# Attention and gated feed-forward on one core: a maxima lead of 13 steps, output tiles in three fp16 products, inputs a pair ahead

**Profile.** One profiled execution on the slowest core, in us unless ns is written; L12 is line 12 of the kernel. 1 busy time (PEld: TensorE's weight loads), 2 busy tenths in 40 slices (PEclk: granted clock), 3 DMA queues, 4 the chain that ended last, 5 costly groups with the idle time before them and its releaser, 6 DMA issues.

```text
span 865.9 us, 19347 instructions
## 1 busy us (share of the span) xinstructions
PE 826.8 (95%) x7456; PEld 320.8 (37%) x7456; DVE 758.0 (88%) x936; ACT 688.0 (79%) x1271; POOL 185.9 (21%) x411
## 2 busy tenths in 40 slices
PE   4898999999999999999999999999999999999988
PEld 2455555555423223233333333333333333333334
DVE  5897888888799999999999999999999999999802
ACT  4455455343699999999999999999999999999973
POOL 3533344335201000001211111111211111111210
PEclk9999999999999999999999999999999999999999
DMA  9112110111211111111112222211111222211222
GB/s 304 62 50 78 58 47 18 36 49 52 67 29 28 31 31 41 32 35 29 42 47 54 59 60 53 52 47 46 48 52 50 60 59 52 52 46 48 77 68 88
DMA packets 63615, 48.49 MB, mean 56 GB/s; under 512 B 23308, under 2 KB 53836, under 8 KB 63524
## 3 DMA queue, kind: packets, MB, share of 16 engines
q1 hardware_dynamic: 63524, 47.26, 19.5%
HBM read 28.57 MB, written 16.90 MB: 53 GB/s over the span
## 4 chain that ended last, share of the span: by engine, by line
PE 71%; DVE 15%; DMA 3%; SPq 2%; issue 2%; ACT 2%; POOL 2%; DVEq 0%; ACTq 0%; POOLq 0%
PE ps L726 24%; PE ps L743 13%; DVE negmax L1114 12%; PE ps L708 11%; PE ps L590 8%; PE ps L618 4%; PE ps L751 3%; DMA qs<-mrows 2%; DMA mrows<-mparts 2%; ACT arena L951 2%; PE ps L567 1%; PE ps L568 1%; PE ps L569 1%; PE ps L607 1%; PE ps L650 1%
## 5 line engine op out<-in xcount | busy, mean ns | idle before, releaser
L1114 DVE TENSOR_REDUCE negmax<-ps 128x2 f32<-128x1024 f32 x512 | 589.9, 1212 | 23.8 <-PE ps L743 19.6
L951 ACT ACTIVATE arena<-ps 128x512 f32<-128x512 f32 x1024 | 557.7, 595 | 45.9 <-PE ps L708 27.8
L726 PE MATMUL ps<-arena 128*32 128x256 f32 x4072 | 326.5, 392 | 2.2 <-issue 2.0
L708 PE MATMUL ps<-qs,ks 51*128 51x512 f16 x1024 | 197.8, 382 | 9.6 <-DMA qs<-mrows 6.0
L743 PE MATMUL ps<-ks,qs 48*128 48x512 f16 x976 | 190.1, 386 | 0.0
L726 PEld LDWEIGHTS ps<-arena 128*32 128x32 f32 x4072 | 80.3, 108 | 123.5 <-issue 118.8
L743 PEld LDWEIGHTS ps<-ks,qs 48*128 48x128 f16 x976 | 46.6, 92 | 198.9 <-DVE negmax L1114 109.9
L890 ACT ACTIVATE side<-ps 128x512 f32<-128x512 f32 x48 | 28.6, 597 | 93.6 <-PE ps L590 93.6
L590 PE MATMUL ps<-arena,side 128*128 128x512 f16 x384 | 89.0, 380 | 0.7 <-DVE side L1048 0.5
L708 PEld LDWEIGHTS ps<-qs,ks 51*128 51x128 f16 x1024 | 49.8, 92 | 89.5 <-ACT arena L951 45.1
L1252 POOL TENSOR_TENSOR side<-side 128x512 f16<-128x512 f32 x48 | 55.9, 1165 | 60.3 <-ACT side L896 59.6
(11 more groups left out here) (98 smaller groups left out, 500.8 us busy)
## 6 DMA issues: line engine op xcount, KB each, us to landing
parts_d<-arena SPq DMA_DIRECT2D x64, 128.0 KB
x_all<-x_dram SPq DMA_DIRECT2D x8, 512.0 KB, 8.9
qs<-parts_d SPq DMA_DIRECT2D x64, 64.0 KB, 2.0
ks<-parts_d SPq DMA_DIRECT2D x64, 64.0 KB, 1.9
o_d<-arena SPq DMA_DIRECT2D x124, 32.0 KB
arena<-o_d SPq DMA_DIRECT2D x24, 128.0 KB
arena<-inv_d SPq DMA_DIRECT2D x48, 64.0 KB
out_dram<-arena SPq DMA_DIRECT2D x24, 128.0 KB, 1.8
```

The source lines that it names most:

```text
L708: mm = pe.matmul(ps[:, score_bank(place(p, kt, 2 * half + a)), :], ks[ring][top:top + ROWS, kt * P:(kt + 1) * P], qs[ring][top:top + ROWS, ...
L726: mm = pe.matmul(ps[32 * j:32 * j + 32, 7, cols], vstage[pl % 2][:, j % 2, kt, :], probs[PER_STEP * (kt % PBUF) + j][:, cols], start=(kt = ...
L951: act.activation(probs[PER_STEP * (kt % PBUF) + j], ps[:, score_bank(place(p, kt, j)), :], ACT.Exp).then_inc(exp_done, 1)
L1114: dve.tensor_reduce(negmax[pl % 2][:, h, :, kt], ps[:, bank:bank + 2, :], AX.X, ALU.max, negate=True).then_inc(max_done, 1)
```

**Timings so far.**

| What | Value |
|---|---|
| Median of three runs | 870.56 us (867.51 to 870.87) |
| Profiled execution, its own time | 867.68 us |
| Its span | 865.9 us |
| TensorE busy | 826.8 us, 95% |
| TensorE weight loads busy | 320.8 us, 37% |
| VectorE busy | 758.0 us, 88% |
| ScalarE busy | 688.0 us, 79% |
| GpSimd busy | 185.9 us, 21% |
| Mean granted TensorE clock | 0.997 of full speed |
| Reductions of line 1114, 512 of them | 589.9 us busy, mean 1212 ns |
| Output tile products of line 751, 96 records | 27.1 us busy, mean 405 ns |

**Computes.**

```python
xn = layernorm(x)                                   # (4, 1024, 256)
q, kv = split_heads(xn @ Wq), split_heads(xn @ Wkv) # 64 heads of (1024, 16)
q, kv = rotary(q), rotary(kv)                       # kv also serves as the values
att = softmax(q * 16**-0.5 @ kv.T)                  # (64, 1024, 1024)
attn_out = join_heads(att @ kv) @ Wout + bout
gate, up = xn @ (w_gate/127).T, xn @ (w_up/127).T   # hidden 768
out = x + attn_out + (silu(gate) * up) @ (w_down/127).T
```

**Patch.**

- The lead of the maxima goes from 12 to 13 steps, so 26 reductions are done in the front stage; the two more fall in its last chunk, one before and one after the turn of q and k.
- The output tiles of the loop (all but the last two) are made as three fp16 products: high by high, high by low, low by high. GpSimd splits the divided tile in two more passes, and once, at pair 2, the output weights, scaled to a fixed top that is found with a reduction on VectorE and a sum over the partitions on TensorE. ScalarE scales the tile back in its copy.
- A tile's inputs are loaded one pair earlier, after the store of the previous pair's output, and the copy of that output on ScalarE comes after the fourth exponential and not after the third in the pairs with a tile.
- The second scaling of the rotary tables is done by ScalarE in place of VectorE. ScalarE's second copy of the turned x, and the low parts of x, of the projection weights, and the moments on VectorE have new places in their chunks.
- The scale between values and weights is put in the output weights by ScalarE, in place of the ones beside the values.

```diff
@@ -54,7 +54,7 @@
 W_TOP = 4096.0
 M_UNIT = (2.0 ** 15, 2.0 ** 5, 1.0)
 MAXES = 2 * BT
-LEAD = 12
+LEAD = 13
 INV_AT = 4
 COPY_O_AT = 1
 TILE_SLOT = 3
@@ -79,7 +79,7 @@
 GATE_BANKS = (6, 0)
 LEAD_BANK = 2
 LEAD_FROM = CPB
-UNITS = 2 * LEAD // (NCHUNK - LEAD_FROM)
+UNITS = KH - 2
 
 
 def build(nc, x, w_q, w_kv, w_out, b_out, w_gate, w_up, w_down, rope, ident, out):
@@ -116,6 +116,10 @@
         wo = sb("wo", [P, HG, DIM], F32)
         bias = sb("bias", [P, DIM], F32)
         wlast = sb("wlast", [P, DIM], F32)
+        wo_hi = sb("wo_hi", [P, HG, DIM], FP16)
+        wo_lo = sb("wo_lo", [P, HG, DIM], FP16)
+        wo_max = sb("wo_max", [P, 2], F32)
+        wo_unit = sb("wo_unit", [P, 2], F32)
 
         x_all = sb("x_all", [P, BATCH * BT, DIM], F32)
         v_all = sb("v_all", [P, BATCH * BT, DIM], F32)
@@ -155,6 +159,8 @@
         qk = carve(CT * 2 * DIM, F32, "p (t n) -> p t n", t=CT)
         front_room = used[0]
         parts = [carve(NPART * CHUNK // 2, FP16, "p (s n) -> p s n", s=NPART) for _ in range(4)]
+        atile_hi = [carve(HG * P // 2, FP16, "p (g n) -> p g n", g=HG) for _ in range(2)]
+        atile_lo = [carve(HG * P // 2, FP16, "p (g n) -> p g n", g=HG) for _ in range(2)]
         assert used[0] <= arena.shape[1]
         used[0] = 0
         wg = carve(KD * HIDDEN // 2, FP16, "p (k n) -> p k n", side, k=KD)
@@ -186,7 +192,9 @@
         otile = [carve(HG * P, F32, "p (g n) -> p g n", g=HG) for _ in range(2)]
         itile = [carve(HG * P, F32, "p (g n) -> p g n", g=HG) for _ in range(2)]
         atile = [carve(HG * P, F32, "p (g n) -> p g n", g=HG) for _ in range(2)]
+        first_res = used[0]
         res = [carve(DIM, F32) for _ in range(2)]
+        whole = arena[:, first_res:first_res + HG * DIM].rearrange("p (g n) -> p g n", g=HG)
         assert used[0] <= front_room
 
         used[0] = 0
...
@@ -318,7 +333,7 @@
         def lead_units(c):
 
             n = max(c - LEAD_FROM, 0) * UNITS
-            return range(n, n + UNITS) if c >= LEAD_FROM else range(0)
+            return range(n, n + UNITS if c + 1 < NCHUNK else 2 * LEAD) if c >= LEAD_FROM else range(0)
 
         def with_tile(p):
             return p >= LAG
...
@@ -465,50 +480,45 @@
                     sp.dma_start(ilast[k][0:rows, g, :], src.unsqueeze(1).to_broadcast((rows // DH, DH, CHUNK))
                                  ).then_inc(landed, 16)
 
-            def slot(p, j, load, rows, tiles):
-
-                for b, t, n, k in tiles:
-                    sp.wait_ge(divided, CREDIT + n - 1)
-                    if n is tiles[0][2]:
-
-                        m = (j + 1) % 2
-                        sp.wait_ge(inv_stored[m], 16 * QH * ((p - 3 - m) // 2 + 1))
-                    load_tile(b, t, k)
+            def tile_of(n):
+                return n // BT, n % BT, n, n % 2
+
+            def load_next(p):
+
+                n = p + 1 - LAG
+                for q in (p - 3, p - 2):
+                    sp.wait_ge(inv_stored[q % 2], 16 * QH * (q // 2 + 1))
+                sp.wait_ge(divided, CREDIT + n - 1)
+                load_tile(*tile_of(n)[0:2], n % 2)
+
+            def slot(p, j, load, rows):
+
+                n = p - LAG
                 if p == PAIRS - 2:
                     sp.wait_ge(inv_stored[0], 16 * QH * (PAIRS - RING) // 2)
                     load_last(0, front_in)
                 if load:
-                    if not isinstance(p, int) or p >= 2:
+                    if p >= 2:
                         sp.wait_ge(scores_done, QH * STEPS * (p - 1))
                     load_pair(p + 2, (j + 2) % RING)
-                if not isinstance(p, int) or p >= 1:
+                if p >= 1:
                     store_o(p - 1, j - 1)
+                if n + 1 >= 0:
+                    load_next(p)
                 if rows:
                     turn_rows(p + 1, j + 1)
-                if not isinstance(p, int) or p >= 1:
+                if p >= 1:
                     store_inv(p - 1, j - 1)
-                for b, t, n, k in tiles:
-                    store_res(b, t, n, k)
+                if n >= 0:
+                    store_res(*tile_of(n))
                 if rows:
                     load_mrows(p + 1, j + 1)
 
-            for p in range(FIRST_SLOT):
-                slot(p, p, True, True, [])
-            for i in range(TILES_FROM):
-                for j in range(FIRST_SLOT, FIRST_SLOT + RING):
-                    slot(i * RING + j, j, True, True, [])
-            for i in range(TURNS - TILES_FROM):
-                for j in range(RING):
-                    tile = (i // 2, i % 2 * RING + j, i * RING + j, j % 2)
-                    slot(i * RING + LAG + j, LAG + j, True, True, [tile])
-            def tile_of(n):
-                return n // BT, n % BT, n, n % 2
-
+            for p in range(PAIRS - 2):
+                slot(p, p, True, True)
             p = PAIRS - 2
-            slot(p, p, False, True, [tile_of(p - LAG)])
+            slot(p, p, False, True)
             p = PAIRS - 1
-            sp.wait_ge(divided, CREDIT + p - LAG - 1)
-            load_tile(*tile_of(p - LAG)[0:2], (p - LAG) % 2)
             sp.wait_ge(divided, CREDIT + p - LAG)
             load_tile(*tile_of(p - LAG + 1)[0:2], (p - LAG + 1) % 2)
             store_o(p - 1, p - 1)
...
@@ -675,7 +685,11 @@
                             pe.wait_ge(rope_read, CT * (c + 1))
                         lead(units[j - 2])
                     gate_up(c, j)
+                if units[UNITS:]:
+                    lead(units[UNITS])
                 turn_qk(c)
+                for n in units[UNITS + 1:]:
+                    lead(n)
 
 
             def free(p, first, last):
...
@@ -747,8 +761,17 @@
             def project_tile(n, k, bank):
 
                 pe.wait_ge(divided, CREDIT + n + 1)
+                if n == 0:
+                    pe.wait_ge(wo_split, 3)
                 for g in range(HG):
-                    mm = pe.matmul(ps[:, bank, 0:DIM], atile[k][:, g, :], wo[:, g, :], start=(g == 0), stop=(g == HG - 1))
+                    if n < LOOP_TILES:
+                        pe.matmul(ps[:, bank, 0:DIM], atile_hi[k][:, g, :], wo_hi[:, g, :], start=(g == 0), stop=False)
+                        pe.matmul(ps[:, bank, 0:DIM], atile_hi[k][:, g, :], wo_lo[:, g, :], start=False, stop=False)
+                        mm = pe.matmul(ps[:, bank, 0:DIM], atile_lo[k][:, g, :], wo_hi[:, g, :],
+                                       start=False, stop=(g == HG - 1))
+                    else:
+                        mm = pe.matmul(ps[:, bank, 0:DIM], atile[k][:, g, :], wo[:, g, :],
+                                       start=(g == 0), stop=(g == HG - 1))
                 mm.then_inc(wout_done, 1)
 
             def last_out(t):
@@ -780,6 +803,9 @@
                         block, of, pair = VALUES.get(slot + 2 * STEPS), p - 1, pl - 1
                     if block:
                         values(of, pair, *block)
+                    elif p == 0 and slot == 3:
+                        pe.wait_ge(wo_max_done, 1)
+                        pe.matmul(ps[:, 7, 0:1], onesf[:, :], wo_max[:, 0:1], start=True, stop=True).then_inc(wo_sum, 1)
                     elif p == 0 and slot:
                         if slot == 1:
                             pe.wait_ge(identh_ready, 1)
...
@@ -839,7 +866,7 @@
             mm.then_inc(spread, 1)
             for t in range(CT, BT):
                 project_back(t)
-            pe.wait_ge(wlast_in, 16 * PER_STEP)
+            pe.wait_ge(wo_scaled, 2)
             pe.wait_ge(normed, 1)
             for t in range(BT):
                 rows = slice(t // CT * HEAD_ROWS, (t // CT + 1) * HEAD_ROWS)
@@ -883,6 +910,13 @@
                     part = slice(o * DIM, (o + 1) * DIM)
                     act.activation(wqkv_hi[:, :, part], wqkv[:, :, part], ACT.Copy, scale=wgain[:, o:o + 1]
                                    ).then_inc(whi_done, 1)
+
+            def second_scale():
+
+                act.wait_ge(rope_read, CT)
+                for o in range(2):
+                    table = rope_sb[:, :, :, o, :]
+                    act.activation(table, table, ACT.Copy, scale=wunit[:, o:o + 1]).then_inc(rope_scaled, 1)
 
             def silu(c, j):
                 act.wait_ge(gate_done, KH * c + j + 1)
@@ -921,18 +955,27 @@
                 high(c, 0)
                 if more:
                     copy_x(c + 1, 0)
+                    if c:
+                        copy_x(c + 1, 1)
                 high(c, 1)
                 silu(c, 2)
-                if more:
-                    copy_x(c + 1, 1)
                 if c == 0:
+                    copy_x(1, 1)
                     high_w()
                 for j in range(3, KH):
                     silu(c, j)
                     high(c, j - 1)
+                if c == 0:
+                    second_scale()
                 high(c, KH - 1)
                 if c < 2:
                     roots(2 * CT + 3 * CT * c, 2 * CT + 3 * CT * (c + 1))
```

(99 more changed lines are left out.)

**Predicted.** The prediction took VectorE and TensorE, both nearly full, to bound the loop in turn. From 870.6 us it took 12 us for the tile pairs (0.55 us times 22) and a net 1 us for the rest: about 857 us, range 850 to 865.

**Effect.** The edit saved 2.4% of the run time.

| | before | after |
|---|---|---|
| Median | 870.56 us (867.51 to 873.39, 5 runs) | 848.77 us (847.64 to 852.67, 5 runs) |
| Ratio, 95% interval | | 0.9763 (0.9733 to 0.9792) |
| Profiled execution, its time | 867.68 us | 852.67 us |
| Its span | 865.9 us | 850.9 us |
| First scores of the attention loop | 229.92 us | 230.15 us |

The kernel is 21.8 us faster by the medians, and the forecast of 857 us (850 to 865) was too high: the gain came to 1.6 times the one that was forecast. The profiled execution of after is the slowest of its five. TensorE's granted clock fell in both front stages, to 0.89 between 80 and 110 us in after and to 0.93 between 25 and 50 us in before, so the first scores in the table don't compare the fronts. The other four executions of after have spans of 845.9 to 847.1 us.

The account below looks back on a forecast made before the run.

Parts of the forecast that it names:

- VectorE and TensorE take turns at the limit: Attention loop, pairs 0 to 31: both engines are nearly full, and the wait that ends last alternates between them.
- the gain of the loop comes from TensorE: Attention loop: the winnable surplus comes from TensorE, which the fp32 tile holds for 1.13 us before the next maxima scores.
- The longer lead: Loop and front: two maxima of 1.13 us leave the loop, 2.3 us; one delays the last down products by about 1 us.
- Its effect on the rows of maxima: Pairs with a tile: rows are combined a step earlier, but their load still queues; 0.1 to 0.3 us of the wait counted.
- Pairs without a tile: Attention loop: at 18.84 us a pair they are near VectorE's floor of 18.1 us for sixteen maxima.
- The surplus of 0.63 us a pair with a tile: Attention loop: the excess over pairs without tiles, times 22, about 14 us, is what the change can win there.
- The three fp16 products: Output tiles on TensorE: six matmuls of 256 columns take about 0.65 us, 0.45 us less than the fp32 tile.
- The tile's early inputs: Output tiles: inputs come a pair ahead, so GpSimd's two added passes of about 0.7 us fall in its idle time.
- The front stage: Before the loop: down products about 1 us later, new maximum adds 0.6 us, moved rope scaling gains at most 1.5 us.
- The rival way: Tiles hold TensorE and ScalarE as long, tile pairs stay 19.5 us, front grows 4 us, to 875 us; chance of slower 0.03.

**Why the forecast had the direction right and the size wrong.**

The main cause is a wait that the longer lead removed. TensorE can't begin a pair before the rows of maxima have come through the sync queue: combine on VectorE, split on GpSimd, turn, store of the inverses, store of the output tile, load; from the combine to the scores that took 7.6 and 8.5 us in two pairs of the trace of before. In 26 of 31 pairs that chain ended after TensorE was ready, and its weight loads waited 14.3 us for it in sum; in the changed kernel they wait 0.2 us. With the lead of 13 steps put alone into the kernel before, the time fell by 11.5 us to 859.39 us; with the lead alone put back in the changed kernel, it rose by 10.6 us to 859.36 us. From the first scores to the end, in the traces, that is 8.3 and 8.0 us of the 15.3 us that the whole change gained there. One reordering in the queue, with 12 steps, brought the wait from 13.1 to 5.9 us and this stretch from 628.7 to 624.5 us. A reciprocal one step later, whose store stands ahead of the rows' load, put 54.9 us of waits back and cost 78 us, of which about 28 us go with the fallen clock (an estimate from pairs in which it fell or held).

- That VectorE and TensorE take turns at the limit, and that the gain of the loop comes from TensorE: right. Of the loop's 15.3 us, TensorE has 9.6 us less busy time and 5.7 us less idle time.
- The longer lead was put at minus 2.3 us for the two reductions that it takes out of the loop, with about 1 us lost ahead of the loop. Its effect on the rows of maxima was counted apart, as 0.1 to 0.3 us a pair with a tile (0.1 us, or 2.2 us in all, went into the sum), and this is the step that failed: 4.5 us for the lead in the loop, and 8 measured. The small size was given because the rows' load would still stand behind the inverses and the store. That is true of the order, but the wait of before was led by the combine, and moving that by a step moved turn, stores and load until the reciprocal led. By the medians the lead is worth 10.6 to 11.5 us, half of the gain. Ahead of the loop it cost 0.5 us at most (first scores at 228.4 us against 227.9 with 12 steps and the same front).
- Pairs without a tile were taken to be near VectorE's floor at 18.84 us and left out. The floor was 18.5 us: they went from 18.88 to 18.52 us, and nine of them gave 3.2 us. An average that holds an undisturbed pair of 18.5 us beside disturbed ones of 19.0 to 19.5 us is no floor.
- The surplus of 0.63 us a pair with a tile was taken as all that the loop can win, about 14 us. The loop went from 636.0 to 620.7 us, 15.3 us. That this is near the forecast for the loop, about 14 us with the two reductions, is luck: the tiles were put too high by nearly as much as the lead was put too low. The surplus itself shrank only from 0.6 to 0.43 us, since both kinds of pairs became shorter; a difference between two kinds of pairs says nothing of a wait that both have.
- The three fp16 products were put at 0.45 us less than the fp32 tile, 9.9 us in all. It is 0.30 us. The estimate compared 1.13 us, a duration that holds the pipeline's tail, with six times the spacing of fp16 products, which does not. From the first product to the next other product it is 1.07 us before and 0.77 us after. The Trainium skill, "FP8 and Floating Point Precision", section "TensorE Precision Notes", says that a true fp32 product takes four passes through the array. By that page, as an estimate, two products make eight passes, against six for three fp16 products each, a ratio of 0.75; this trace agrees with 0.77/1.07 = 0.72. With the tiles back in fp32 the changed kernel took 854.69 us, 5.9 us more, as much as 0.29 us in each of 21 pairs.
- The tile's early inputs, which had been given no price, are worth about 1 us together with the other small changes of the loop. Without them the queue has no room: when the rows were loaded first in the kernel before, TensorE waited 16.5 us for the divided tile, and the time rose to 885.35 us.
- The front stage was put at about plus 1 us with everything, and it gained 2.1 to 2.6 us. The first rows here are of two traces whose clock stayed at 1.00 in the front: the kernel before with the rows loaded first, and the changed kernel with the lead of 12 steps. Their first scores come at 227.9 and 225.8 us. The kernel before with the lead of 13 steps and the changed kernel with fp32 tiles, both at 0.93 between 25 and 50 us, have theirs at 228.4 and 225.7 us.

```profile
L707 PE MATMUL ps<-qs,ks x1024: 372/386/631, 227.9 to 865.1; 51*128 51x512 f16 x171
```

```profile
L722 PE MATMUL ps<-qs,ks x1024: 372/386/387, 225.8 to 839.3; 51*128 51x512 f16 x171
```

With the new order of the low parts and the table's scaling the chunk after 95 us takes 25.13 or 25.14 us in every run, with the old one 25.77 or 25.78 us. These rows show it, of before and then of after, each from one chunk's low parts to the next one's. In the two traces at a clock of 1.00 it holds for three chunks only, 0.63 to 0.70 us each; the last three take 0.6 us more, 1.1 us less and 0.8 us more (by the starts of the sums into x).

```profile
96.13 2.48 DVE L1054 TENSOR_TENSOR arena<-ps,arena 128x512 f16<-128x512 f32 x4 [1.18 <-ACT arena L904]
121.90 2.48 DVE L1054 TENSOR_TENSOR arena<-ps,arena 128x512 f16<-128x512 f32 x4 [1.18 <-ACT arena L904]
```

```profile
97.33 2.48 DVE L1100 TENSOR_TENSOR arena<-ps,arena 128x512 f16<-128x512 f32 x4 [1.18 <-ACT arena L938]
122.47 2.48 DVE L1100 TENSOR_TENSOR arena<-ps,arena 128x512 f16<-128x512 f32 x4 [1.18 <-ACT arena L938]
```

The terms in the traces: 8 us for the lead, 6 us for the three products, 1 us for the rest of the loop, 2.1 to 2.6 us for the front stage. With 15.3 us for the loop that is 17.4 to 17.9 us, and the fastest executions of the two kernels are 17.9 us apart. The other 4 us of the 21.8 us between the medians go along with the granted clock, which was lower in most executions of before; about 3 us of them show in the medians of the lead. The forecast had no term for the clock, and that the change itself brought it about is not shown. Which of the moves in the front stage brings its gain was not taken apart; no run changed one of them alone.

The rival way, slower at 875 us because the tile holds TensorE as long as before and the front grows, did not come about: the tile's time fell, with six weight loads in place of four and not twice as many, and the front became shorter.

**What to carry to other kernels.**

Where engines look full, look for the transfer whose landing starts each round, and follow its chain back through the queue to the operation that heads it; moving that head by a step can be worth more than the arithmetic, and how much room is left shows in how early the transfer lands. Take a floor from the one undisturbed round, not from an average of rounds. Waits of an engine's loads and of its products can cover the same time, so don't add them. And compare the granted clock of the executions before a difference of medians is shared out among the changes. Compare instructions by the spacing from their first to the next other instruction, not a duration of one with a spacing of the other.

**What the runs showed of the hardware.**

- In the run with the late reciprocal TensorE's products waited for the rows 29 times, 1.6 us in the mean, up to 2.1 us; its granted clock was 0.88 from 500 to 600 us, while from 300 to 415 us, in pairs without a tile, six waits of 1.2 us in the mean left it at 1.00. The Trainium skill, "TensorE: Matmul & The Clock Gate", section "HAM oscillation — how this bites in real kernels", tells of a kernel whose clock falls each time it waits for a transfer. This trace agrees in part: the clock fell to the lower level at some of the waits, as at 512.2 us (1.77 us long, 0.51 from 511.8 to 522.1 us), and held at others as long, as at 759.0 us (1.78 us, in a pair of 20.8 us).
- The front stage lost its clock in some runs and not in others, at the same place in the same work: 0.89 between 80 and 110 us in the profiled run of after, 1.00 in that of the lead of 12 steps. The chunk took 28.87 us in the one (68.46 to 97.33) and 25.00 us in the other (68.00 to 93.00), so this fall cost 3.9 us.
- The weight loads of a tile took 190 ns each in fp32, four a tile, and 95 to 98 ns each in fp16, six a tile: 0.76 us against 0.58 us, so more loads were still less time in sum.
